# Inverse roots of the squared norms in the local blocks: one GpSimd clamp and one GpSimd power for each tile

## The chip, the cores and the metric

The kernel runs on the 8 cores of one Trainium2 chip. Each core takes one of the 8 sequences of 512 tokens with 128 channels, and works through the whole network alone, with no traffic between cores. The metric is the device time of one launch in microseconds (us), taken of the slowest core. Engines are TensorE (PE), VectorE (DVE), ScalarE (ACT), GpSimd (POOL) and SyncE (SP).

## What is computed

Four sublayers stand one behind the other: a multi-head attention, a feed-forward of two "local attention" layers, a gated delta-rule attention, and a small feed-forward. The change is in the second, whose layer is, cut to what matters:

```python
def l2norm(t):
    return t / jnp.clip(jnp.linalg.norm(t, axis=-1, keepdims=True), 1e-12)

def _layer(x, wqkv, qs, ksc, wo, lg, lb, w1, b1, w2, b2):
    h = shift_token(x)
    q, k, v = jnp.split(h @ wqkv, 3, axis=-1)        # 8 heads of 64 each
    q = l2norm(q) * qs
    k = l2norm(k) * ksc
    q, k = rotary_xpos(q, k)                          # q*cos*scale + rotate_half(q)*sin*scale, k alike
    o = local_attention(q, k, v)                      # windows of 64, own window and the one before
    x = x + o @ wo
    ...                                               # layer norm, gated feed-forward
    return x
```

So each token has 16 inverse norms (8 heads of queries, 8 of keys). The kernel makes the sum of squares of each, clamps it at 1e-24, and needs its power of -1/2. The factor of a key is multiplied into the rotated keys, the factor of a query goes into the scale of the exponential of the softmax.

## The kernel before

The program is written engine by engine, each with its own list of instructions; semaphores order them. It has four blocks with a barrier of all engines between them: attention (0 to 100 us in the profile), local block 0 (100 to 173), local block 1 (173 to 241), and the delta block with the last feed-forward (to the end). In the text "the first block" and "the second block" are the two local ones, both made by `local_block`.

A local block has four tiles t of 128 tokens. For the part up to the softmax the work is:

- TensorE projects queries and keys of tile t into two PSUM banks (`project`). Banks are used in turn, so that tile t waits for the products of tile t-2.
- ScalarE squares them (`square`, tile `sq`). VectorE multiplies them with the rotary tables: `rotate` writes `rot` (128x1024: queries and keys), `rotate_swapped` writes the swapped halves into `swap` (two instructions), which has two buffers, so that tile t waits for the addition of tile t-2. `sum_squares` reduces `sq` into `sums` (128x16). Semaphores: `product`, `squared`, `summed`.
- GpSimd adds `swap` to `rot` (`add_swap`, L1061), waits for the tile's roots, and multiplies the keys by them (`scale`, L1068). Its queue is: for each t, add_swap(t), (roots), scale(t). Then TensorE turns queries and keys (`turn_qk`, L786), ScalarE copies them (`copy_qk`), and TensorE makes the scores (`score`, L813).
- `roots(engine, ..., t)` (L737) is the clamp (L740) and the inverse root. On VectorE `rsqrt_steps` (L104 to L111) makes it in eight instructions: a first guess by integer arithmetic on the bits, and two polishing steps. On GpSimd `rsqrt_plain_steps` (L120 to L129) does it in eleven. Each instruction waits for the one before it, by `link`. Tiles 0, 1, 2 are done by VectorE, ahead of `rotate_swapped(1)`, `maxima(0)` and `maxima(1)`; tile 3 by GpSimd (`POOL_ROOTS = 3`).
- VectorE's `maxima(t)` takes the negated row maxima of the scores (L1126, into `low`) and multiplies them by the query roots (L1127, into `low_scaled`). ScalarE's `exponential(t)` (L996) uses both. VectorE's queue runs: rotate, roots, maxima, rotate_swapped and sum_squares of the tiles in turn, then denominators(0), maxima(2), scale_out(0), denominators(1), copy_out(0), and on to the outputs of the tiles.
- TensorE's queue runs: project 0, 1, the four value projections, project 2, turn_qk(0), score(0), project 3, turn_qk(1), score(1), turn_probs(0), turn_qk(2), weigh(0), score(2), turn_out(0), turn_probs(1), project_out(0), turn_qk(3), weigh(1) and so on. `weigh(0)` (L847) also waits for all products of tile 3.

A power with exponent -1/2 stands in the kernel before, too: the layer norms' roots are made on GpSimd by `rsqrt_power` (L135), on 128x4 values at a time; `minus_half` is a column of -0.5.

## Time and profile before

| | before |
|---|---|
| median of 3 runs, us | 352.17 (350.37 to 353.23) |
| span of the profiled execution, slowest core, us | 339.7 (the other cores 332.4 to 338.9) |
| PE busy | 284.4 us, 84% |
| DVE busy | 211.4 us, 62%, 598 instructions |
| ACT busy | 140.8 us, 41% |
| POOL busy | 96.2 us, 28%, 141 instructions |

The profile is of one execution, on its slowest core. The span reaches from the first to the last instruction; the time of a run also has what lies ahead of and behind them, here some 12.5 us. In the rows a start is in us from the span's start, the second number is the length in us, L is a line of the kernel. Rows of the timeline merge like instructions that follow each other (x8: eight of them). The note in brackets is how long the engine sat idle before, and what ended that. The starts of VectorE's instructions can lie a little ahead of the end of the one before, since they overlap.

### The profile page before, as it was taken

How to read it: one execution, taken by the hardware profiler on the slowest of the kernel's cores; microseconds unless marked ns; L12 is line 12 of the kernel's file. 1: busy time of each engine (PE TensorE's matmuls, PEld its weight loads, DVE VectorE, ACT ScalarE, POOL GpSimd, SP SyncE). 2: the span in 40 equal slices, each digit the busy share in tenths (PEclk: the TensorE clock that was granted, in tenths of full speed). 3: DMA queues.
4: the chain of work that ended last, by engine and by line, in shares of the span. 5: the costliest groups of instructions: out<-in, count | busy, mean ns of one | idle time of the engine just before them, and what ended most of it. 6: DMA issues, size and time to landing. Idle time of an engine off the chain costs nothing. (4 is left out here: it accounts for less than half of the span.)

```text
span 339.7 us, 7397 instructions; the slowest of 8 cores (332.4 to 339.7 us)
## 1 busy us (share of the span) xinstructions
PE 284.4 (84%) x2920; PEld 214.6 (63%) x2920; DVE 211.4 (62%) x598; ACT 140.8 (41%) x279; POOL 96.2 (28%) x141
## 2 busy tenths in 40 slices
PE   5999999999779866887989668799699995873992
PEld 5547666667456445675664446776589995763951
DVE  2476567641156999556539996647489995324634
ACT  2565656565423468451436675612326200101120
POOL 6711114351013557017545462100222500000201
PEclk9976999999978899899798999999687997555797
DMA  4883000000006630000005000000000000000001
GB/s 105 254 297 85 0 3 0 3 3 0 2 0 162 222 82 2 2 2 2 0 0 108 3 2 3 0 2 0 0 2 3 3 0 3 4 4 2 2 0 31
DMA packets 11010, 11.86 MB, mean 35 GB/s; under 512 B 4832, under 2 KB 7776, under 8 KB 10976
## 3 DMA queue, kind: packets, MB, share of 16 engines
q1 hardware_dynamic: 10832, 11.13, 11.6%
q8 instruction: 23, 0.38, 0.5%
q10 hardware_dynamic: 144, 0.26, 0.2%
q14 instruction: 11, 0.09, 0.1%
HBM read 8.77 MB, written 0.26 MB: 27 GB/s over the span
## 5 line engine op out<-in xcount | busy, mean ns | idle before, releaser
L190 PE MATMUL ps<-ident 128*128 128x128 f32 x372 | 53.3, 306 | 8.8 <-DMA ident<-in_ident 3.6
L190 PEld LDWEIGHTS ps<-ident 128*128 128x128 f32 x372 | 50.9, 220 | 10.6 <-issue 6.6
L599 DVE TENSOR_REDUCE a_negm<-ps 128x2 f32<-128x1024 f32 x32 | 38.5, 1222 | 19.2 <-PE ps L320 18.8
L497 ACT ACTIVATE a_prob<-ps 128x512 f32<-128x512 f32 x64 | 34.3, 602 | 11.1 <-PE ps L342 11.1
L342 PE MATMUL ps<-a_qx,a_kz 128*128 128x256 f32 x128 | 25.9, 313 | 1.5 <-ACT a_prob L497 1.0
L996 ACT ACTIVATE b_prob<-ps,b_low_scaled,b_root 128x128 f32<-128x128 f32 x64 | 23.3, 480 | 5.6 <-DVE b_low_scaled L1127 5.6
L342 PEld LDWEIGHTS ps<-a_qx,a_kz 128*128 128x128 f32 x128 | 20.8, 202 | 6.1 <-ACT a_prob L497 3.4
L320 PE MATMUL ps<-a_kz,a_qg 128*128 128x512 f32 x64 | 24.4, 466 | 0.3 <-DVE a_kz L628 0.2
L1061 POOL TENSOR_TENSOR b_rot<-b_rot,b_swap 128x1024 f32<-128x1024 f32 x8 | 18.9, 2366 | 17.1 <-DVE b_swap L1108 17.1
L348 PE MATMUL ps<-a_prob,a_va 128*32 128x256 f32 x256 | 17.9, 385 | 0.0
L766 PE MATMUL ps<-b_wqkv,b_h_in 128*128 128x512 f32 x32 | 15.9, 631 | 0.2 <-ACT b_h_in L1018 0.2
L320 PEld LDWEIGHTS ps<-a_kz,a_qg 128*128 128x128 f32 x64 | 10.8, 210 | 7.2 <-issue 5.9
L135 POOL TENSOR_TENSOR c_norm_y_root<-c_norm_y_var,minus_half 128x4 f32<-128x4 f32 x1 | 1.0, 1007 | 46.5 <-DVE c_norm_y_var L157 46.5
L577 POOL CAST a_m_pad<-a_negm 128x8 bf16<-128x8 f32 x8 | 1.8, 220 | 43.8 <-DVE a_negm L599 37.9
L1084 POOL TENSOR_TENSOR b_y_plus<-y,b_b 128x128 f32<-128x128 f32 x8 | 3.7, 457 | 35.1 <-DVE y L1151 35.1
L863 PE MATMUL ps<-b_wo,b_oT 128*128 128x128 f32 x64 | 10.2, 307 | 4.0 <-DVE b_oT L1113 3.6
L1383 PE MATMUL ps<-c_w_taps,c_xp 128*128 128x256 f32 (+1 forms) x64 | 12.7, 361 | 0.0
L1605 ACT ACTIVATE c_uw<-ps 128x256 f32<-128x256 f32 x4 | 1.5, 384 | 26.7 <-PE ps L1458 26.7
L1097 DVE TENSOR_TENSOR b_rot<-ps,b_direct 128x1024 f32<-128x1024 f32 (+1 forms) x10 | 10.1, 1007 | 3.7 <-PE ps L766 2.9
L863 PEld LDWEIGHTS ps<-b_wo,b_oT 128*128 128x128 f32 x64 | 8.6, 208 | 5.8 <-DVE b_oT L1113 5.5
L1383 PEld LDWEIGHTS ps<-c_w_taps,c_xp 128*128 128x128 f32 x64 | 11.1, 219 | 1.4 <-ACT c_xp L1612 0.4
L1745 DVE TENSOR_TENSOR c_w_eye_u<-c_w_eye_u,c_rank 128x60 f32<-128x60 f32 (+18 forms) x55 | 11.4, 242 | 0.2
(358 smaller groups left out, 629.6 us busy)
## 6 DMA issues: line engine op xcount, KB each, us to landing
b_past<-b_v SPq DMA_DIRECT2D x14, 128.0 KB, 4.0
b_wqkv<-in_b_wqkv SPq DMA_DIRECT2D x2, 768.0 KB, 7.0
c_w_taps<-in_c_taps SPq DMA_DIRECT2D x1, 768.0 KB, 4.6
b_w<-in_b_w SPq DMA_DIRECT2D x2, 341.0 KB, 7.5
b_wo<-in_b_wo SPq DMA_DIRECT2D x2, 256.0 KB, 7.3
b_direct<-in_b_direct SPq DMA_DIRECT2D x2, 256.0 KB, 5.1
b_swap<-in_b_swap SPq DMA_DIRECT2D x2, 256.0 KB, 5.2
a_kz<-a_kg SPq DMA_DIRECT2D x8, 64.0 KB, 2.2
```

The lines of the kernel that those rows point to most:

```text
L190: pe.matmul(m.ps[:, bank, at:at + P], m.ident[:], m.ident[:], start=True, stop=True)
L320: pe.matmul(out, qg[:, g, tile(qt)], kz[:, g, j + i, :], start=True, stop=True).then_inc(s.scored, 1)
L342: last = pe.matmul(ps[:, EX + k % 3, half(i)], kz[:, g, j, tile(2 * pair + i)], qx[:, v, :], start=True, stop=True)
L348: return pe.matmul(ps[rows(j, QUAD), OUT, 0:HALF], va[:, kt, GH * (v // 2) + j, :], prob[:, q % 3, j, half(i)], start=kt == 0, stop=kt == ...
L497: act.activation(prob[:, q % 3, j, :], ps[:, EX + exp_item(e) % 3, :], ACT.Exp).then_inc(s.act_served, 1)
L599: dve.tensor_reduce(negm[:, g, qt, j:j + 2], ps[:, bank:bank + 2, :], AX.X, ALU.max, negate=True).then_inc(s.dve_served, 1)
L766: last = pe.matmul(ps[:, bank + i, :], h_in[:, tile(t)], w.wqkv[:, i * INNER:(i + 1) * INNER], start=True, stop=True)
L863: last = pe.matmul(ps[:, OUT, 0:P], oT[:, c, tile(t)], w.wo[:, c, :], start=c == 0, stop=c == 3)
L996: last = act.activation(prob[:, t % 2, a, c, :], scores(t)[:, at, :], ACT.Exp, bias=low_scaled[:, t % 2, at:at + 1], scale=root[:, t, head ...
L1061: pool.tensor_tensor(rot[:, t, :, :], rot[:, t, :, :], swap[:, t % 2, :, :], ALU.add).then_inc(s.added, 1)
L1383: last = pe.matmul(to, xp[:, at:at + P], w.taps[:, k, columns], start=k == 0, stop=k == TAPS - 1)
L1745: n = up(chain, dve.tensor_tensor(target, target, view, ALU.add))
```

## The change

In both local blocks the roots of all four tiles are made on GpSimd: one clamp and one `tensor_tensor` with the power, on 128x16, between the addition and the scaling of the same tile. VectorE's calls of `roots` and GpSimd's plain steps are gone, with `POOL_ROOTS` and the scratch tile `root_t`. `rsqrt_steps` stays for the feed-forward's norm. Behind the removed lines all line numbers are lower by 14 to 18 (L1061 becomes L1047).

```diff
--- before.py
+++ after.py
@@ -113,20 +113,6 @@
         last.then_inc(done, 1)
     else:
         link(dve, c, last)
-
-
-def rsqrt_plain_steps(pool, c, v, y, t, done):
-
-    link(pool, c, pool.tensor_scalar(y.bitcast(I32), v.bitcast(I32), -0.5, float(MAGIC), ALU.mult, ALU.add))
-    for first, (scale, shift) in ((True, (1.0, -10.0 / 3.0)), (False, (-0.5, 1.5))):
-        link(pool, c, pool.tensor_tensor(t[0], y, y, ALU.mult))
-        link(pool, c, pool.tensor_tensor(t[0], t[0], v, ALU.mult))
-        link(pool, c, pool.tensor_scalar(t[1], t[0], scale, shift, ALU.mult, ALU.add))
-        if first:
-            link(pool, c, pool.tensor_tensor(t[1], t[1], t[0], ALU.mult))
-            link(pool, c, pool.tensor_scalar(t[1], t[1], 0.375, 5.0 * 0.375, ALU.mult, ALU.add))
-            link(pool, c, pool.tensor_tensor(y, y, t[1], ALU.mult))
-    pool.tensor_tensor(y, y, t[1], ALU.mult).then_inc(done, 1)
 
 
 def rsqrt_power(pool, m, ready, done, v, y):
@@ -713,7 +699,7 @@
     prob, pT, oT = sb("prob", [P, 2, 2, 4, P]), sb("pT", [P, 2, 2, 4, P]), sb("oT", [P, 4, S])
     low, low_scaled, rden = (sb(n, [P, 2, H1]) for n in ("low", "low_scaled", "rden"))
     den = sb("den", [P, H1])
-    sums, root, root_t = (sb(n, [P, NT, 2 * H1]) for n in ("sums", "root", "root_t"))
+    sums, root = (sb(n, [P, NT, 2 * H1]) for n in ("sums", "root"))
     f_var, f_root, f_tmp, f_diff = (sb(n, [P, NT]) for n in ("f_var", "f_root", "f_tmp", "f_diff"))
     half_stats, half_mv = sb("half_stats", [P, NT, 2, 6]), sb("half_mv", [P, NT, 2, 2])
 
@@ -726,7 +712,6 @@
     SC = lambda t: 4 if t % 2 == 0 else 0
     scores = lambda t: ps[:, SC(t):SC(t) + 2, :].rearrange("p a (c k) -> p (a c) k", c=4)
     heads = lambda a: a.rearrange("p j (h d) -> p j h d", h=H1)
-    POOL_ROOTS = 3
 
 
     WARM_Y, WARM_IN, WARM_OUT, WARM_FF, WARM_DOWN = 9, 5, (4, 3), 3, 8
@@ -734,11 +719,12 @@
     GATE, VALUE = (0, 1, 2), (3, 4, 5)
     DOWN = (0, 3, 6, 7)
 
-    def roots(eng, count, steps, scratch, t):
-
-        eng.wait_ge(s.summed, t + 1)
-        link(eng, count, eng.tensor_scalar(sums[:, t, :], sums[:, t, :], 1e-24, None, ALU.max))
-        steps(eng, count, sums[:, t, :], root[:, t, :], scratch, s.roots)
+    def roots(pool, t):
+
+        pool.wait_ge(s.summed, t + 1)
+        link(pool, pool_chain, pool.tensor_scalar(sums[:, t, :], sums[:, t, :], 1e-24, None, ALU.max))
+        pool.tensor_tensor(root[:, t, :], sums[:, t, :], m.minus_half[:].to_broadcast([P, 2 * H1]),
+                           ALU.pow).then_inc(s.roots, 1)
 
     with nc.Block() as block:
         @block.sync
@@ -1075,8 +1061,7 @@
             pool.memset(scratch[:], 0.0).then_inc(s.set_pool, 1)
             for t in range(NT):
                 add_swap(t)
-                if t >= POOL_ROOTS:
-                    roots(pool, pool_chain, rsqrt_plain_steps, (root_t[:, 2, :], root_t[:, 3, :]), t)
+                roots(pool, t)
                 scale(t)
             for t in range(NT):
 
@@ -1190,18 +1175,15 @@
             sum_squares(0)
             dve.wait_ge(s.squared, 2)
             rotate(1)
-            roots(dve, chain, rsqrt_steps, root_t[:, 0, :], 0)
             rotate_swapped(1)
             sum_squares(1)
             dve.wait_ge(s.squared, 3)
             rotate(2)
-            roots(dve, chain, rsqrt_steps, root_t[:, 1, :], 1)
             maxima(0)
             rotate_swapped(2)
             sum_squares(2)
             dve.wait_ge(s.squared, 4)
             rotate(3)
-            roots(dve, chain, rsqrt_steps, root_t[:, 0, :], 2)
             maxima(1)
             rotate_swapped(3)
             sum_squares(3)
```

GpSimd's queue in the first block, from the first addition (L1061) on, before:

```order
L1061 TENSOR_TENSOR b_rot<-b_rot,b_swap 128x1024 [waits product_local0]
L1068 TENSOR_TENSOR b_rot<-b_rot,b_root 128x512 [waits added_local0,roots_local0]
L1061 TENSOR_TENSOR b_rot<-b_rot,b_swap 128x1024 [waits product_local0]
L1068 TENSOR_TENSOR b_rot<-b_rot,b_root 128x512 [waits added_local0,roots_local0]
L1061 TENSOR_TENSOR b_rot<-b_rot,b_swap 128x1024 [waits product_local0]
```

There the scaling (L1068) of a tile waits for roots that come from VectorE. For tile 3 the clamp (L740) and the plain steps stand in between; their first rows are:

```order
L1061 TENSOR_TENSOR b_rot<-b_rot,b_swap 128x1024 [waits product_local0]
L740 TENSOR_SCALAR b_sums<-b_sums 128x16 [waits summed_local0]
L120 TENSOR_SCALAR b_root<-b_sums 128x16 [waits pool_local0]
L122 TENSOR_TENSOR b_root_t<-b_root 128x16 [waits pool_local0]
L123 TENSOR_TENSOR b_root_t<-b_root_t,b_sums 128x16 [waits pool_local0]
L124 TENSOR_SCALAR b_root_t<-b_root_t 128x16 [waits pool_local0]
```

Eight more such steps follow before the scaling. The same place now, tiles 0 and 1 (L1047 is the addition, L1054 the scaling):

```order
L1047 TENSOR_TENSOR b_rot<-b_rot,b_swap 128x1024 [waits product_local0]
L725 TENSOR_SCALAR b_sums<-b_sums 128x16 [waits summed_local0]
L726 TENSOR_TENSOR b_root<-b_sums,minus_half 128x16 [waits pool_local0]
L1054 TENSOR_TENSOR b_rot<-b_rot,b_root 128x512 [waits added_local0,roots_local0]
L1047 TENSOR_TENSOR b_rot<-b_rot,b_swap 128x1024 [waits product_local0]
L725 TENSOR_SCALAR b_sums<-b_sums 128x16 [waits summed_local0]
L726 TENSOR_TENSOR b_root<-b_sums,minus_half 128x16 [waits pool_local0]
L1054 TENSOR_TENSOR b_rot<-b_rot,b_root 128x512 [waits added_local0,roots_local0]
```

The clamp (L725) and the power (L726) have moved between addition and scaling in each tile, and the addition of tile 1 stands behind the power of tile 0.

VectorE's queue in the first block before, from the rotation of tile 2 (`b_rot<-ps,b_direct`) to the scaled maximum of tile 0 (`b_low_scaled`):

```order
L1097 TENSOR_TENSOR b_rot<-ps,b_direct 128x1024 [waits squared_local0]
L740 TENSOR_SCALAR b_sums<-b_sums 128x16 [waits summed_local0]
L104 TENSOR_SCALAR b_root<-b_sums 128x16 [waits dve_local0]
L105 TENSOR_TENSOR b_root_t<-b_root 128x16 [waits dve_local0]
L106 TENSOR_TENSOR b_root_t<-b_root_t,b_sums 128x16 [waits dve_local0]
L107 SCALAR_TENSOR_TENSOR b_root_t<-b_root_t 128x16 [waits dve_local0]
L108 SCALAR_TENSOR_TENSOR b_root<-b_root_t,b_root 128x16 [waits dve_local0]
L109 TENSOR_TENSOR b_root_t<-b_root 128x16 [waits dve_local0]
L110 SCALAR_TENSOR_TENSOR b_root_t<-b_root_t,b_sums 128x16 [waits dve_local0]
L111 SCALAR_TENSOR_TENSOR b_root<-b_root_t,b_root 128x16 [waits dve_local0]
L1126 TENSOR_REDUCE b_low<-ps 128x8 [waits scored_local0,roots_local0]
L1127 TENSOR_TENSOR b_low_scaled<-b_low,b_root 128x8 [waits dve_local0]
```

And now, up to the first swapped product of tile 2:

```order
L1082 TENSOR_TENSOR b_rot<-ps,b_direct 128x1024 [waits squared_local0]
L1111 TENSOR_REDUCE b_low<-ps 128x8 [waits scored_local0,roots_local0]
L1112 TENSOR_TENSOR b_low_scaled<-b_low,b_root 128x8 [waits dve_local0]
L1093 TENSOR_TENSOR b_swap<-ps,b_swap 128x16x32 [waits added_local0]
L1093 TENSOR_TENSOR b_swap<-ps,b_swap 128x16x32
```

The nine instructions of the roots are gone; the maxima stand right behind the rotation, with their wait for scores and roots.

## Rows read from the trace of the kernel before

**Rows 1.** The page's head, and its first line of busy times.
```profile
span 339.7 us, 7397 instructions; the slowest of 8 cores (332.4 to 339.7 us)
...
PE 284.4 (84%) x2920; PEld 214.6 (63%) x2920; DVE 211.4 (62%) x598; ACT 140.8 (41%) x279; POOL 96.2 (28%) x141
```

**Rows 2.** Timeline, second block, GpSimd: start, length, engine, line, operation, names, [idle before <-releaser].
```profile
179.83 2.37 POOL L1061 TENSOR_TENSOR b_rot<-b_rot,b_swap 128x1024 f32<-128x1024 f32 x1 [5.31 <-DVE b_swap L1108]
183.98 1.05 POOL L1068 TENSOR_TENSOR b_rot<-b_rot,b_root 128x512 f32<-128x512 f32 x1 [1.78 <-DVE b_root L111]
185.18 2.37 POOL L1061 TENSOR_TENSOR b_rot<-b_rot,b_swap 128x1024 f32<-128x1024 f32 x1 [0.15 <-DVE b_swap L1108]
189.40 1.04 POOL L1068 TENSOR_TENSOR b_rot<-b_rot,b_root 128x512 f32<-128x512 f32 x1 [1.85 <-DVE b_root L111]
...
196.09 1.04 POOL L1068 TENSOR_TENSOR b_rot<-b_rot,b_root 128x512 f32<-128x512 f32 x1 [1.78 <-DVE b_root L111]
...
201.08 0.26 POOL L740 TENSOR_SCALAR b_sums<-b_sums 128x16 f32<-128x16 f32 x1
201.43 0.20 POOL L120 TENSOR_SCALAR b_root<-b_sums 128x16 int32<-128x16 int32 x1
...
204.70 1.04 POOL L1068 TENSOR_TENSOR b_rot<-b_rot,b_root 128x512 f32<-128x512 f32 x1
```

**Rows 3.** Timeline, second block, VectorE.
```profile
189.24 1.22 DVE L1126 TENSOR_REDUCE b_low<-ps 128x8 f32<-128x1024 f32 x1
190.49 0.17 DVE L1127 TENSOR_TENSOR b_low_scaled<-b_low,b_root 128x8 f32<-128x8 f32 x1
190.58 1.28 DVE L1108 TENSOR_TENSOR b_swap<-ps,b_swap 128x512 f32<-128x512 f32 x2
...
202.54 0.17 DVE L1127 TENSOR_TENSOR b_low_scaled<-b_low,b_root 128x8 f32<-128x8 f32 x1
```

**Rows 4.** Timeline, second block, TensorE's matmuls.
```profile
187.65 1.07 PE L813 MATMUL ps<-b_kT,b_qT 64*64 64x128 f32 x32
...
193.14 1.10 PE L813 MATMUL ps<-b_kT,b_qT 64*64 64x128 f32 x32
195.51 1.09 PE L827 MATMUL ps<-ident,b_prob 128*128 128x128 f32 x8 [1.27 <-ACT b_prob L996]
197.19 1.09 PE L786 MATMUL ps<-ident,b_rot 128*128 128x128 f32 x8 [0.58 <-POOL b_rot L1068]
198.65 0.24 PE L847 MATMUL ps<-b_past,b_pT 128*64 128x64 f32 x1 [0.37 <-issue]
```

**Rows 5.** GpSimd's groups by line and form: count | busy us, mean ns | idle before.
```profile
L1068 POOL TENSOR_TENSOR b_rot<-b_rot,b_root 128x512 f32<-128x512 f32 x8 | 8.4, 1044 | 11.2 <-DVE b_root L111 11.1
...
L135 POOL TENSOR_TENSOR b_norm_root<-b_norm_var,minus_half 128x4 f32<-128x4 f32 x2 | 2.0, 1022 | 18.4 <-DVE b_norm_var L157 18.4
...
L122 POOL TENSOR_TENSOR b_root_t<-b_root 128x16 f32<-128x16 f32 x4 | 0.9, 217 | 0.3
...
L1279 POOL TENSOR_SCALAR c_w_rest<-c_w_mix 128x4 f32<-128x4 f32 x1 | 0.2, 203 | 3.6 <-ACT c_w_mix L1052 3.6
```

**Rows 6.** Timeline: GpSimd (one row) and VectorE (two), ends of the first and second block.
```profile
155.73 3.86 POOL L1267 TENSOR_TENSOR c_w_taps<-c_w_taps,c_w_w 128x384 f32<-128x384 f32 x4
...
157.73 0.92 DVE L1240 TENSOR_TENSOR b_f_var<-b_f_var,b_f_diff 128x4 f32<-128x4 f32 x1
...
225.99 0.16 DVE L1240 TENSOR_TENSOR b_f_var<-b_f_var,b_f_diff 128x4 f32<-128x4 f32 x1
```

**Rows 7.** Timeline, first block: GpSimd's first addition, VectorE's scaled maximum of tile 2.
```profile
109.64 2.37 POOL L1061 TENSOR_TENSOR b_rot<-b_rot,b_swap 128x1024 f32<-128x1024 f32 x1 [5.50 <-DVE b_swap L1108]
...
132.57 0.17 DVE L1127 TENSOR_TENSOR b_low_scaled<-b_low,b_root 128x8 f32<-128x8 f32 x1
```

**Rows 8.** Timeline, TensorE: output projection of tile 0 in either block.
```profile
135.32 2.08 PE L863 MATMUL ps<-b_wo,b_oT 128*128 128x128 f32 x8
...
205.29 1.16 PE L863 MATMUL ps<-b_wo,b_oT 128*128 128x128 f32 x8 [0.39 <-DVE b_oT L1113]
```

## The prediction

> **What bounds the kernel now.** I read the page's head first: the profiled execution spans 339.7 us on its slowest core [rows 1]; the median of the runs is 352.17 us, so some 12.5 us lie around the span, and I add the change in the span to 352.17. The trace ends its chain of waits at the last barrier between blocks, so it says nothing of the two local blocks; but each block ends at a barrier of all engines, and what a block loses is lost to the end. So the timelines of GpSimd, VectorE and TensorE inside a local block decide. I read the second block, from 174 us, with the first one (from 100 us) as a second sample.
>
> There the reader is to see a chain that runs tile by tile. GpSimd adds the swapped half (2.37 us), waits for the tile's roots, and scales the keys with them (1.05 us) [rows 2]. TensorE's transposes of tile 2 at 197.19 wait for that scaling, which began at 196.09 and ended at 197.13 [rows 2, 4]. Scores, maxima, exponentials follow. GpSimd idles for 5.31 us ahead of the first addition and for 1.78 us ahead of most scalings, because VectorE makes the roots. VectorE does them between its own products, nine small instructions to a tile; from the end of the first addition at 182.20 to the first scaling at 183.98 pass 1.78 us [rows 2]. In tile 3 GpSimd makes the roots itself, from its clamp at 201.08 to its scaling at 204.70, 3.62 us. That detour is off the path: what releases ScalarE's exponentials of tile 2 is VectorE's scaled maximum, at 202.54 and 0.17 long, so done at 202.71 [rows 3]. I take the end of this instruction, "the mark", as the measure of the stage. The mark of the first block is 132.57 + 0.17 = 132.74 [rows 7]. Everything that follows it (exponentials 2, output tile 0, tiles 1 to 3) is queued behind it.
>
> **What the change removes.** VectorE loses nine instructions for each of tiles 0, 1, 2. But what frees VectorE helps only where VectorE's own queue ends the wait. Tile 2's transposes (197.19) stand on TensorE's queue behind the transposes of tile 0's probabilities, at 195.51 for 1.09 us, so until 196.60 [rows 4]. If tile 2's keys were ready early, the gain would be 197.19 - 196.60 = 0.6 us at most. So the removal by itself is worth at most 1.2 us over both blocks. TensorE's other waits of this stretch are behind its own projections and ScalarE's copies, which do not change.
>
> **What it adds.** To each of the eight tiles a clamp and a power of 128x16 on GpSimd, between the addition and the scaling. The clamp starts at 201.08, lasts 0.26, and the next instruction starts at 201.43: 0.35 with the wait [rows 2]. The gap behind it, 0.09 us, I take for each wait of GpSimd on itself; behind a scaling it is 185.18 - 185.03 = 0.15. The price of the power, p, isn't in the trace at this size. The same operation at 128x4 takes 1.02 us; a plain one takes 0.20 at 128x4 and 0.22 at 128x16 [rows 5]. The power's own work at four columns is then 1.02 - 0.20 = 0.82, or 0.205 a column. Two bounds: if all of it belongs to the instruction and not to its columns, p is 1.02 + 0.02 = 1.04; if it goes by columns, p = 0.20 + 16 x 0.205 = 3.48. I take 3.48. A plain operation's columns cost 0.8 us for 512 (1.04 against 0.22), some 1.6 ns each, so loading and storing is nothing here and 0.82 us must be arithmetic of the power, which a program has to do for each column. The value halfway, 2.3, stays inside the range.
>
> By the Trainium skill, GPSIMD Engine Reference, section 3.1, an elementwise instruction has a fixed dispatch cost and then about 2.6 cycles per element; by that figure twelve more columns would be 0.03 us, an estimate, and the time would come out as in the third rival below. The trace shows no power at another width, so it can't decide.
>
> **The sum in the second block.** The first addition ends at 179.83 + 2.37 = 182.20, as before [rows 2]. Clamp at 182.29, power 0 from 182.64 to 186.12, scaling 0 from 186.21 to 187.26 (before: 183.98). From one power to the next GpSimd then needs 3.48 + 0.09 + 1.05 + 0.15 + 2.37 + 0.09 + 0.35 = 7.58 us. The scalings of before stand 5.42 and 6.69 apart (183.98, 189.40, 196.09) [rows 2]. So GpSimd becomes the engine that is waited for. Power 1 runs from 190.22 to 193.70.
>
> **A second cost, the wait of VectorE for GpSimd.** In the first block four GpSimd products of 128x384 run back to back from 155.73 to 159.59. VectorE's sum of two SBUF tiles of four columns, at 157.73 beside them, takes 0.92 us and ends at 158.65; the third product ends at 155.73 + 3/4 x 3.86 = 158.63. The same sum in the second block, with GpSimd idle, takes 0.16 [rows 6]. So a small VectorE instruction between SBUF tiles stands still until the GpSimd instruction beside it is done. The Trainium skill, SBUF — State Buffer, section "SBUF: two separate sides", has the rule: VectorE instructions with two SBUF inputs and GpSimd instructions take one pair of ports in turn, and hold it for a whole instruction. By that rule the mark of each tile waits for the power; the trace agrees for plain products and shows no such pair with a power.
>
> The scaled maximum reads two SBUF tiles, the maxima and the roots. Before, it never met a running GpSimd instruction of length: it lasts 0.17 [rows 3]. Now it does, by GpSimd's own rhythm. Scores 0 ended at 187.65 + 1.07 = 188.72, 4.74 behind the start of scaling 0 [rows 2, 4]; now at 190.95. The reduction starts 0.1 later and the scaled maximum 1.25 behind that (189.24 to 190.49, [rows 3]), at 192.30. Power 1 runs until 193.70, so it ends at 193.72, 1.3 us late. Behind it on VectorE stand the swapped products of tile 2 (1.28 us, started 0.08 ahead of the end), done at 194.92, and for these GpSimd waits with addition 2: at 195.00, when scaling 1 (193.79 to 194.84) has just let it go. Power 2: 197.81 to 201.29. Scores 1 end 193.14 + 1.10 - 189.40 = 4.84 behind scaling 1, at 198.63; scaled maximum ready at 199.98, held until 201.31. Swapped products 3 done at 202.51, addition 3 at 202.59 to 204.96, power 3 from 205.40 to 208.88.
>
> Tile 2's transposes start at 202.49 behind scaling 2 (201.38 to 202.43) and end at 203.58. The weighing of tile 0 follows at once. From its start at 198.65 [rows 4] to the scaled maximum at 202.54 passed 3.89 us, so this would be ready at 207.49. Power 3 holds it until 208.90. Before: 202.71. The second block loses 6.19 us.
>
> **The first block.** Its first addition ends at 109.64 + 2.37 = 112.01 [rows 7]. The same 208.90 - 182.20 = 26.70 us behind it give 138.71 against 132.74: 5.97 us. Nothing behind the mark is bought back: scaling 3 now ends 1.1 us behind the mark and before ended 3.0 behind it (204.70 + 1.05 against 202.71), but the transposes of tile 3 stand behind other TensorE work. Sum: 6.19 + 5.97 = 12.2 us, so 352.17 + 12.2 = **364.3 us**, a span of 351.9.
>
> **Rivals.**
> - *The power doesn't hold VectorE.* If GpSimd lets the ports go while it computes, only the rhythm is left: scaling 2 starts at 190.93 + 3p = 201.37, the mark ends 6.28 later at 207.65. Losses 4.94 and 4.72, together 9.7: 361.8 us. For it: a power computes long and moves little. Against: the held step of [rows 6] ended with the GpSimd instruction to 0.02 us.
> - *A price between the bounds.* Without the hold both blocks lose 6p - 11.2, with it 8p - 15.7 from p = 2.2 on. At p = 3.0 that is 8.3 with the hold (360.5); at 2.45 it is 3.5 without and 3.9 with it (about 355.9), the edge of 1%.
> - *The price belongs to the instruction.* p = 1.04, no slower than before, and the other side of my forecast. Scaling 2 would come at 190.93 + 3.12 = 194.05, ahead of 196.09; TensorE's queue limits the gain to the 1.2 us above, 351.0 us. It decides below p = 1.87, where 6p - 11.2 is nil. For it: plain operations hardly grow from 4 to 16 columns. Against: 0.82 us at four columns is far more than any plain instruction's fixed part.
> - *TensorE's clock.* Longer waits could cost the clock. Eight matmuls of the output projection took 2.08 us in the first block at 135.32, behind such a wait, and 1.16 in the second [rows 8]. Two such stretches more would be about 2 us on top: 366.3.
>
> **How the numbers follow.** Main case with the price by column and the hold: 0.48, of which 0.08 with the lower clock. No hold: 0.15. A price between: 0.17. A fixed price: 0.20. 1% of this kernel is 3.5 us, about what a measurement of it can tell from no change. The fixed price ends within 1%, but for 0.03 that may lie below; from the middle case I take 0.02 (p under 2.45) to the same side. So faster 0.03, within 1% 0.19, slower 0.78. The range leaves out most of the fixed price and what is above p = 4.0 (8 x 4.0 - 15.7 = 16.3): 354 to 368.5 us. The likeliest case's own range, p from 3.2 to 3.7, is 362 to 366.5.
>
> **What would show it.** The power of 128x16: 3.5 us or 1.0, with scalings some 7.6 us apart. The scaled maxima of tiles 0 to 2: 1.3 to 1.5 us long in place of 0.17, ending with a power; if they stay at 0.17, the hold is wrong. The mark at about 139 and 215 us (the second block starts 6 us later). GpSimd busy 96 us before; now plus 8 x (0.26 + 3.48) less the twelve small steps twice (5.2): about 121. VectorE's 54 small instructions gone. A power near 1 us makes the prediction wrong at its largest term.

## The result, and the profile after

| | before | after |
|---|---|---|
| median of 4 runs, us | 351.54 (350.37 to 353.23) | 358.42 (357.97 to 358.98) |
| ratio after / before | | 1.021 (95%: 1.013 to 1.030) |
| span of the profiled execution, slowest core | 339.7 | 356.8 |
| granted TensorE clock of that core | 0.88 | 0.81 |
| PE / DVE / ACT / POOL busy | 284.4 / 211.4 / 140.8 / 96.2 | 302.5 / 203.2 / 141.8 / 115.3 |
| mark, us behind the end of the first addition, block 1 / 2 | 20.73 / 20.51 | 23.44 / 23.53 |

The kernel is 6.9 us slower, where 12.2 were forecast. The range held the time, the likeliest case's own range (362 to 366.5) did not. The head of the page, and its line of busy times:

```profile
span 356.8 us, 7335 instructions; the slowest of 8 cores (346.9 to 356.8 us)
PE 302.5 (85%) x2920; PEld 227.6 (64%) x2920; DVE 203.2 (57%) x544; ACT 141.8 (40%) x279; POOL 115.3 (32%) x133
```

VectorE's 54 instructions are gone (598 to 544) and GpSimd works 19 us more. The first trap is the span: it grew by 17.1 us, the time by 6.9. The run that was profiled took 358.63 us, so only 1.8 us lie around its span. The "12.5 us around the span" of the prediction came from laying the median of the runs beside a profiled execution that was itself some 10 us faster (339.7 + 1.8 = 341.5 against 352.17), at a higher granted clock. More on that below.

GpSimd's groups by line and form (count | busy us, mean ns | idle before) give the price of the power:

```profile
L726 POOL TENSOR_TENSOR b_root<-b_sums,minus_half 128x16 f32<-128x16 f32 x8 | 23.4, 2926 | 0.7
...
L725 POOL TENSOR_SCALAR b_sums<-b_sums 128x16 f32<-128x16 f32 x8 | 2.1, 259 | 0.1
```

2.93 us, not 3.48. The timeline of GpSimd in the second block (start, length; answers to [rows 2]):

```profile
194.40 2.92 POOL L726 TENSOR_TENSOR b_root<-b_sums,minus_half 128x16 f32<-128x16 f32 x1
197.41 1.04 POOL L1054 TENSOR_TENSOR b_rot<-b_rot,b_root 128x512 f32<-128x512 f32 x1
198.41 2.36 POOL L1047 TENSOR_TENSOR b_rot<-b_rot,b_swap 128x1024 f32<-128x1024 f32 x1
200.74 0.25 POOL L725 TENSOR_SCALAR b_sums<-b_sums 128x16 f32<-128x16 f32 x1
201.07 2.92 POOL L726 TENSOR_TENSOR b_root<-b_sums,minus_half 128x16 f32<-128x16 f32 x1
204.07 1.04 POOL L1054 TENSOR_TENSOR b_rot<-b_rot,b_root 128x512 f32<-128x512 f32 x1
```

In this stretch no idle time is left on GpSimd: from one power to the next pass 201.07 - 194.40 = 6.67 us, where the scalings of before stood 5.42 and 6.69 apart. So the engine has become the one that is waited for, as the prediction's rhythm says, at 6.67 in place of 7.58. VectorE's scaled maxima of tiles 0, 1, 2 in the same block (answer to [rows 3]):

```profile
196.78 0.17 DVE L1112 TENSOR_TENSOR b_low_scaled<-b_low,b_root 128x8 f32<-128x8 f32 x1
...
203.62 0.17 DVE L1112 TENSOR_TENSOR b_low_scaled<-b_low,b_root 128x8 f32<-128x8 f32 x1
...
210.65 0.17 DVE L1112 TENSOR_TENSOR b_low_scaled<-b_low,b_root 128x8 f32<-128x8 f32 x1
```

The one at 203.62 runs in the middle of the power of 201.07 to 203.99, and the one at 196.78 inside that of 194.40 to 197.32. Both take 0.17 us. The hold of VectorE by the power did not happen. In the three profiles of the changed kernel (this one, after_again and after_third) 87 scaled maxima begin and end inside a power, and every one takes 0.17 us.

TensorE's granted clock is the third thing to read, in the windows of the second block (columns: stretch, length, busy time and instructions of PE, PEld, DVE, ACT, POOL, then the granted clock, DMA share, GB/s):

```profile
196.00:200.00 4.00, 2.98 (x12) 1.40 (x10) 3.96 (x6) 1.74 (x3) 3.92 (x3) 0.81 0.00 0
...
204.00:208.00 4.00, 3.36 (x51) 2.53 (x48) 3.44 (x5) 3.07 (x6) 3.84 (x4) 0.81 0.00 0
208.00:212.00 4.00, 1.79 (x38) 1.51 (x37) 2.58 (x4) 3.03 (x10) 3.72 (x2) 0.81 0.01 4
212.00:216.00 4.00, 4.00 (x22) 3.64 (x21) 3.01 (x6) 2.67 (x7) 0.13 (x1) 0.57 0.00 0
```

This core runs at 0.81 in every window of 4 us from 184 to 212, and falls to 0.57 behind the one in which TensorE is busy least (1.79 of 4 us). Cores of either kernel stand at 0.81 in some executions and at 1.00 in others, both with lower stretches in between, so two profiles can't be laid side by side without looking at the clock first.

### The profile page after: what moved, and what is told of

Its sections match the earlier page's. It is cut to its first block and busy times, and to the rows that moved or that the text cites. A ratio compares the mean times of both kernels' runs of the same rounds, so it can differ in the third digit from the quotient of the medians.

```text
span 356.8 us, 7335 instructions; the slowest of 8 cores (346.9 to 356.8 us)
## 1 busy us (share of the span) xinstructions
PE 302.5 (85%) x2920; PEld 227.6 (64%) x2920; DVE 203.2 (57%) x544; ACT 141.8 (40%) x279; POOL 115.3 (32%) x133
## 5 line engine op out<-in xcount | busy, mean ns | idle before, releaser
L176 PE MATMUL ps<-ident 128*128 128x128 f32 x372 | 56.3, 318 | 8.5 <-DMA ident<-in_ident 3.6
L176 PEld LDWEIGHTS ps<-ident 128*128 128x128 f32 x372 | 53.9, 231 | 10.3 <-issue 6.2
L726 POOL TENSOR_TENSOR b_root<-b_sums,minus_half 128x16 f32<-128x16 f32 x8 | 23.4, 2926 | 0.7
L1047 POOL TENSOR_TENSOR b_rot<-b_rot,b_swap 128x1024 f32<-128x1024 f32 x8 | 18.9, 2366 | 11.7 <-DVE b_swap L1093 11.7
L1111 DVE TENSOR_REDUCE b_low<-ps 128x8 f32<-128x1024 f32 x8 | 9.8, 1224 | 15.7 <-PE ps L799 12.5
L752 PE MATMUL ps<-b_wqkv,b_h_in 128*128 128x512 f32 x32 | 17.4, 683 | 0.0
L772 PEld LDWEIGHTS ps<-ident,b_rot 128*128 128x128 f32 x64 | 9.2, 169 | 9.4 <-POOL b_rot L1054 9.4
L772 PE MATMUL ps<-ident,b_rot 128*128 128x128 f32 x64 | 10.9, 328 | 4.9 <-POOL b_rot L1054 4.9
L1082 DVE TENSOR_TENSOR b_rot<-ps,b_direct 128x1024 f32<-128x1024 f32 (+1 forms) x10 | 10.1, 1008 | 8.3 <-ACT b_sq L958 4.7
L849 PE MATMUL ps<-b_wo,b_oT 128*128 128x128 f32 x64 | 12.1, 349 | 3.1 <-DVE b_oT L1098 3.1
L1365 PE MATMUL ps<-c_w_taps,c_xp 128*128 128x256 f32 (+1 forms) x64 | 14.1, 391 | 0.2 <-ACT c_xp L1594 0.2
## 6 DMA issues: line engine op xcount, KB each, us to landing
b_w<-in_b_w SPq DMA_DIRECT2D x2, 341.0 KB, 7.4
```

Source lines behind the costliest of these rows:

```text
L176: pe.matmul(m.ps[:, bank, at:at + P], m.ident[:], m.ident[:], start=True, stop=True)
L726: pool.tensor_tensor(root[:, t, :], sums[:, t, :], m.minus_half[:].to_broadcast([P, 2 * H1]), ALU.pow).then_inc(s.roots, 1)
L752: last = pe.matmul(ps[:, bank + i, :], h_in[:, tile(t)], w.wqkv[:, i * INNER:(i + 1) * INNER], start=True, stop=True)
L772: last = pe.transpose(ps[:, bank, tile(c)], rot[:, t, j, tile(c)], m.ident[:])
L1047: pool.tensor_tensor(rot[:, t, :, :], rot[:, t, :, :], swap[:, t % 2, :, :], ALU.add).then_inc(s.added, 1)
L1365: last = pe.matmul(to, xp[:, at:at + P], w.taps[:, k, columns], start=k == 0, stop=k == TAPS - 1)
```

## Comparing at equal clock

Every run lists span and mean granted clock of each core. Pooled over the runs of the study the cores fall into bands. A core of the kernel before spans 334.8 us at a clock of 0.918 and 344.9 at 0.842, so 10.1 us go with 0.076 of clock. This is more than the whole change is worth. So I compare within bands (mean span in us, number of cores in brackets, spread of single cores some 2 us):

| kernel | clock 0.90 and above | clock 0.83 to 0.86 |
|---|---|---|
| before | 334.8 (140) | 344.9 (108) |
| after | 340.7 (52) | 348.1 (86) |
| e2_cheap | 331.6 (21) | 345.5 (32) |
| e3_more | 347.3 (5) | 355.8 (3) |
| e4_tile3 | 334.6 (24) | 344.9 (21) |
| e5_tiles23 | 338.9 (9) | 347.1 (15) |
| e7_fill | 338.5 (38) | 353.3 (18) |
| e8_fill_before | 333.8 (34) | 345.4 (29) |

The change costs 5.9 us on a core at high clock and 3.2 on a core at the lower one. Most runs end with a core at the lower clock or below it. Below 0.83 lie 30 cores of the kernel before (354.6 us) and 34 of the changed one (357.0 us), both at 0.809 in the mean, so there the change costs some 2.4 us, with single cores further apart than in the bands. The slowest core of each of the four runs in the table of the result is among those 34 (356.2 to 357.2 us at 0.809 to 0.813). So the 6.9 us are more than the change costs at an equal clock; the rest goes with the clock of these launches, and whether the change has a part in that clock is not settled. One caution on the bands: a stretch of low clock behind a wait lowers the mean clock of its core too, so a comparison at equal mean clock can hide some of what the change costs by such stretches.

## Experiments

**The change again (after_again).**

> The changed kernel, unchanged, beside the kernel before on one chip. Rhythm theory: GpSimd's power of 128x16 (2.93 us) sets the pace of the tiles, and the marks (end of the scaled maximum of tile 2, counted from the end of the first addition) come 2.7 and 3.0 us later than before in the two blocks, 5.7 us together; the time is 5.5 to 7 us above before at the same TensorE clock. Clock rival: the longer waits of TensorE lower its clock, which then costs another 2 us or more; then the cores of this kernel show a lower granted clock than those of the kernel before in the same round, and at equal clock the spans differ by under 5 us.

Measured: 364.11 us (6 runs) against 359.23 of the kernel before (11 runs, 346.23 to 362.96) on a second chip, +4.9. The sign holds. Scaled maxima are held in this kernel, but not by the power. GpSimd and VectorE on core 0, first block:

```profile
114.01 2.92 POOL L726 TENSOR_TENSOR b_root<-b_sums,minus_half 128x16 f32<-128x16 f32 x1
117.01 1.04 POOL L1054 TENSOR_TENSOR b_rot<-b_rot,b_root 128x512 f32<-128x512 f32 x1
```
```profile
115.85 1.22 DVE L1111 TENSOR_REDUCE b_low<-ps 128x8 f32<-128x1024 f32 x1 [4.11 <-PE ps L799]
117.10 0.97 DVE L1112 TENSOR_TENSOR b_low_scaled<-b_low,b_root 128x8 f32<-128x8 f32 x1
```

The scaled maximum starts behind the power, inside the plain scaling, and ends at 118.07, when that ends (118.05). So it is the plain instruction that holds. In the three profiles of this kernel 26 of 192 scaled maxima last longer than 0.2 us; every one of them runs beside a scaling and ends with it, to 0.03 us.

**The price by width (e1_widths).** The kernel before, with powers of six widths on GpSimd while VectorE makes the feed-forward's roots:

```diff
+ for i, n in enumerate((32, 16, 8, 4, 2, 1)):
+     pool.tensor_tensor(ladder[i + 1][:, 0:n], ladder[0][:, 0:n],
+                        m.minus_half[:].to_broadcast([P, n]), ALU.pow).then_inc(s.climbed, 1)
```

> The kernel before, with six more powers on GpSimd into spare tiles near the end of the second local block (behind the fourth output row's sum with the bias), of 32, 16, 8, 4, 2 and 1 columns, on a constant. Price by column with a fixed part (from 1.008 us at 4 and 2.926 at 16 columns): 0.37 + 0.16 n, so 5.48, 2.93, 1.65, 1.01, 0.69 and 0.53 us. Price of the instruction by steps of 16 columns: 32 columns 5.8, and 8 nearer 1.0. The power of 32 columns runs beside VectorE's twelve steps on four columns. If a power holds VectorE as the plain products of 128x384 did, the first of those steps with two SBUF inputs takes up to 4 us; if it holds for each of its accesses only, the steps stay at 0.16 to 0.2 us.

GpSimd's groups by form, core 3:

```profile
L1093 POOL TENSOR_TENSOR b_ladder<-b_ladder,minus_half 128x32 f32<-128x32 f32 x1 | 5.4, 5441 | 0.0
L1093 POOL TENSOR_TENSOR b_ladder<-b_ladder,minus_half 128x16 f32<-128x16 f32 x1 | 2.9, 2905 | 0.0
...
L1093 POOL TENSOR_TENSOR b_ladder<-b_ladder,minus_half 128x8 f32<-128x8 f32 x1 | 1.6, 1633 | 0.0
...
L1093 POOL TENSOR_TENSOR b_ladder<-b_ladder,minus_half 128x4 f32<-128x4 f32 x1 | 1.0, 1006 | 0.0
...
L1093 POOL TENSOR_TENSOR b_ladder<-b_ladder,minus_half 128x2 f32<-128x2 f32 x1 | 0.7, 695 | 0.0
L1093 POOL TENSOR_TENSOR b_ladder<-b_ladder,minus_half 128x1 f32<-128x1 f32 x1 | 0.6, 554 | 0.0
```

From 32 to 4 columns the price falls by (5.441 - 1.006) / 28 = 0.158 us a column, and 1.006 - 4 x 0.158 = 0.37 us are left over. The price goes by columns, but the fixed part is nearly twice the 0.20 of a plain instruction. VectorE's small steps between SBUF tiles (start, length) beside the first of these powers, which runs 5.44 us from 227.65:

```profile
229.53 0.17 DVE L1247 TENSOR_TENSOR b_f_var<-b_f_var,b_f_diff 128x4 f32<-128x4 f32 x1
...
231.12 0.16 DVE L111 SCALAR_TENSOR_TENSOR b_f_root<-b_f_tmp,b_f_root 128x4 f32<-128x4 f32 x1
```

All of them take 0.15 to 0.17 us. The power holds nothing.

**The same place with plain products (e6_plain).** Four products of 128x384 stand where the powers stood:

```diff
+ for i in range(4):
+     pool.tensor_tensor(ladder[i + 1][:, :], ladder[0][:, :],
+                        m.minus_half[:].to_broadcast([P, 384]), ALU.mult).then_inc(s.climbed, 1)
```

> The kernel before with four plain products of 128x384 into spare tiles where the run with the widths had its powers, so beside VectorE's twelve small steps of the second block. Hold by plain instructions alone: here the steps with two SBUF inputs stand still until a product ends, three of them by 0.3 to 0.8 us, and the feed-forward's root comes 1.5 to 3 us later than beside the power of 32 columns. If the first block's long steps had another reason (the loads, the weights' tile), all stay at 0.16 to 0.2 us.

GpSimd and VectorE, core 5:

```profile
231.38 3.18 POOL L1093 TENSOR_TENSOR b_ladder<-b_ladder,minus_half 128x384 f32<-128x384 f32 x4
```
```profile
233.07 0.73 DVE L1245 SCALAR_TENSOR_TENSOR b_f_diff<-b_f_diff 128x4 f32<-128x4 f32 x1
233.83 0.75 DVE L1247 TENSOR_TENSOR b_f_var<-b_f_var,b_f_diff 128x4 f32<-128x4 f32 x1
234.62 0.17 DVE L104 TENSOR_SCALAR b_f_root<-b_f_var 128x4 int32<-128x4 int32 x1
```

The first of these steps ends at 233.80 and the second at 234.58, 0.8 us apart as the products are (3.18 / 4), the last product ending at 234.56. The third, behind the products, takes 0.17. On core 3 of the same run, where it still runs beside a product, it takes 0.76 as well, though it reads one SBUF tile only. With e1 this settles it: the same VectorE steps in the same place are held by a plain product of 0.8 us and not by a power of 5.4 us.

**The power's cost taken away (e2_cheap).** The changed kernel with a subtraction in place of the power and a clamp at 1 from above, so that the softmax gets roots that are not the reference's; counts and shapes stay.

```diff
-        link(pool, pool_chain, pool.tensor_scalar(sums[:, t, :], sums[:, t, :], 1e-24, None, ALU.max))
+        link(pool, pool_chain, pool.tensor_scalar(sums[:, t, :], sums[:, t, :], 1.0, None, ALU.min))
-                           ALU.pow).then_inc(s.roots, 1)
+                           ALU.subtract).then_inc(s.roots, 1)
```

> The changed kernel with a subtraction in place of the power, 128x16 on GpSimd at the same place (about 0.22 us), and a clamp from above at 1.0 in place of the one from below; the roots are not inverse roots here, the rest is as before. It shows what is left of the change when the power costs nothing. Rhythm theory: the loss is gone, and the marks come 0 to 0.6 us earlier than in the kernel before; time 0 to 1.2 us under before. If the moved order itself (addition of the next tile behind the roots) costs something, it stays above before.

Measured: 352.61 us against 359.23 of the kernel before in the same session (8 and 11 runs, both with wide scatter), and in the bands -3.2 us at high clock, +0.6 at the lower. VectorE and TensorE in the second block, core 4, clock 1.00:

```profile
179.86 1.23 DVE L1111 TENSOR_REDUCE b_low<-ps 128x8 f32<-128x1024 f32 x1 [1.29 <-PE ps L799]
...
192.70 0.17 DVE L1112 TENSOR_TENSOR b_low_scaled<-b_low,b_root 128x8 f32<-128x8 f32 x1
```

The first addition ended at 173.85, so the mark comes 192.87 - 173.85 = 19.02 us behind it; on a full-clock core of the kernel before it comes 20.43 behind. So with roots that cost next to nothing on GpSimd the move gains 1.4 us in a block, not 0.6: the first scaling starts 0.61 us behind the addition in place of 1.78, and VectorE now waits 1.29 us for the scores of tile 0, where before it came to them late (scores done at 188.72, reduction at 189.24 in [rows 3]). It also says that all of the loss comes with the power's own time.

**A longer power (e3_more).** A second power of 128x4 ahead of each.

```diff
+        pool.tensor_tensor(spare[:, t, 0:4], sums[:, t, 0:4],
+                           m.minus_half[:].to_broadcast([P, 4]), ALU.pow)
```

> The changed kernel with one more power of 128x4 into a spare tile ahead of each tile's power of 128x16: 1.01 us and a gap of some 0.05 more on GpSimd for each tile. Rhythm theory: the mark stands behind three powers, so each block loses 3 x 1.05 = 3.2 us more, 6.3 together: 12 to 13 us above the kernel before. If only one power of a block were on the path: 2 us more; with all four: 8.4 more.

Measured: 376.81 us (5 runs), and in the bands, with few cores (5 and 3), 6.6 and 7.7 us above the changed kernel; at high clock that is 12.5 above the kernel before, within the 12 to 13 expected. In a block three powers stand ahead of the mark; each costs 1.04 us more and the rhythm is 7.65 (202.72 - 195.07 between scalings). Three times 0.98 in each of two blocks are 5.9 us. The rest shows in the scaled maximum of tile 2, which now falls into a scaling (GpSimd and VectorE, core 3):

```profile
210.35 1.04 POOL L1056 TENSOR_TENSOR b_rot<-b_rot,b_root 128x512 f32<-128x512 f32 x1
210.45 0.97 DVE L1114 TENSOR_TENSOR b_low_scaled<-b_low,b_root 128x8 f32<-128x8 f32 x1
```

This mark comes 211.42 - 183.01 = 28.41 us behind the first addition, 3.9 later than on a full-clock core of the changed kernel (24.49, below), though its scaling of tile 2 starts only 2.9 later.

**The power for some tiles only (e4_tile3, e5_tiles23).** The kernel before, with the power for tile 3, or for tiles 2 and 3; VectorE keeps the others.

```diff
+    POWER = (3,)        # e5_tiles23: (2, 3), and VectorE's roots of tile 2 gone
...
+        if t in POWER:
+            eng.tensor_tensor(root[:, t, :], sums[:, t, :], m.minus_half[:].to_broadcast([P, 2 * H1]),
+                              ALU.pow).then_inc(s.powered, 1)
```

> The kernel before with one part of the change alone: tile 3's roots by the power on GpSimd in place of the plain steps (2.93 + 0.35 against 3.62 us), tiles 0 to 2 on VectorE as before. Rhythm theory: tile 3's roots are off the path to the mark, so nothing changes, marks 20.4 to 21.5 us behind the first addition as before, time within 0.3% of before. If a power on GpSimd cost something wherever it stands (ports, clock), about a quarter of the loss would show, 1.3 to 1.7 us.

> The kernel before with the power for tiles 2 and 3, VectorE's nine instructions gone for tile 2 alone. Rhythm theory, reckoned from the rows of before: the clamp and the power stand behind the third addition and end some 1.5 us after VectorE's steps did, of which 0.4 are won back at the weighing of tile 0, so the mark comes 1.0 to 1.2 us later in each block, the time about 2.2 us above before. If the loss came by the sum of all tiles' powers alike, it would be half of 5.2, also some 2.6; if it came from tiles 0 and 1 alone, nil.

Measured: 348.03 and 354.03 us against 350.67 (8 runs). In the bands e4 is the kernel before to 0.2 us: tile 3 is off the path with either way of making its roots. e5 costs 4.1 us at high clock and 2.2 at the lower; 2.2 were expected, so at high clock the expectation was too low. On a full-clock core its mark comes 23.19 us behind the first addition, 2.76 more than before, from one power. Its scaling of tile 2 starts 198.88 - (181.05 + 2.37) = 15.46 behind the first addition; in [rows 2] it is 196.09 - 182.20 = 13.89. That is 1.6 us. The rest of the 2.8 falls into a stretch of low clock: this core stands at 0.80 from 200 to 202 and at 0.50 from 202 to 204, and its scores of tile 2 take 1.73 us in place of 1.10. The last runs below take up such stretches. So most of the loss at high clock (4.1 of 5.9 us) needs no rhythm over many tiles: one power ahead of one scaling on the path is enough.

**TensorE kept busy in its waits (after_third, e7_fill, e8_fill_before).** On full-clock cores the clock falls behind a wait. TensorE of the changed kernel, after_third, core 0, second block, transposes of tiles 1 and 2, and the windows there:

```profile
192.03 1.09 PE L772 MATMUL ps<-ident,b_rot 128*128 128x128 f32 x8 [1.55 <-POOL b_rot L1054]
...
198.69 1.97 PE L772 MATMUL ps<-ident,b_rot 128*128 128x128 f32 x8 [0.95 <-POOL b_rot L1054]
```
```profile
196.00:200.00 4.00, 2.40 (x14) 2.17 (x15) 3.97 (x6) 1.77 (x4) 3.92 (x3) 0.78 0.00 0
200.00:204.00 4.00, 3.58 (x70) 2.71 (x68) 0.89 (x3) 3.74 (x10) 3.92 (x3) 0.79 0.02 4
```

The eight transposes of tile 2 take 1.97 us in place of 1.09, behind waits of 2.12, 1.55, 1.27 and 0.95 us. The granted clock of that core is 0.50 from 199 to 201, which is 1.2 GHz in place of 2.4. The edit puts matmuls whose result nobody reads ahead of the waits; e8 has the last part alone, on the kernel before.

```diff
+            FILL, FILL_OUT = (10, 6, 4, 0), 12      # e8_fill_before: (0, 0, 0, 0), 12
-                 pe.wait_ge(s.scaled, t + 1)
...
+                keep_warm(m, pe, TQ, FILL[t])
+                pe.wait_ge(s.scaled, t + 1)
...
+                if t == 0:
+                    keep_warm(m, pe, TQ, FILL_OUT)
```

> The changed kernel once more, on the chip on which the next two run, so that they have it beside them. At equal granted clock both theories want its cores some 3.5 to 5.5 us longer than those of the kernel before (cores at 0.90 and above: 340 against 335 us; at 0.83 to 0.86: 349 against 345). On the clock: so far 82% of its cores ran below 0.86, of the kernel before 59%. If the longer waits of TensorE lower the clock, that stays so here (75% or more against 60%); if the clock is only the chip's own, the shares come out alike.

> The changed kernel, with matmuls whose result nobody reads put on TensorE's queue ahead of its longer waits of a local block (10, 6 and 4 ahead of the transposes of tiles 0, 1 and 2, 12 ahead of the output transposes of tile 0). Theory that waits cost the clock: the stretches at about 0.6 behind the waits go, the eight transposes behind them take about 1.1 us in place of up to 2.0, the cores that run at the high clock end 1 to 2 us earlier than those of the changed kernel (339 against 340.5), and the mean clock of all cores does not fall. Rival that the clock has nothing to do with the waits: no difference at all within 0.5 us, or a lower mean clock, since TensorE works more, and 1 to 3 us more. The GpSimd rhythm of 6.68 us stays in either case.

> The kernel before, with 12 such matmuls ahead of the output transposes of tile 0 in each local block, where its trace shows the eight matmuls of the output projection at 2.08 us in the first block and 1.16 in the second. Theory that the wait costs the clock: 1.1 both times, and about 1 us less over the launch at equal clock (345 to 344). Rival: nothing, within 0.5 us either way, or more time with more work of TensorE.

Measured on one chip: before 347.77 (17 runs), after_third 350.82 (14 runs, +3.1), e7_fill 355.02 (7 runs), e8_fill_before 348.19 (8 runs). In this batch 48% of the cores of the changed kernel ran below 0.86 and 35% of those of the kernel before. That is a smaller gap than before it, and doesn't decide whether the change itself lowers the clock of a whole launch. e7_fill on core 0, TensorE and windows of the same stretch:

```profile
193.54 1.06 PE L176 MATMUL ps<-ident 128*128 128x128 f32 x8
194.65 1.09 PE L775 MATMUL ps<-ident,b_rot 128*128 128x128 f32 x8
```
```profile
196.00:200.00 4.00, 4.00 (x80) 3.53 (x76) 2.21 (x5) 3.46 (x10) 3.92 (x3) 1.00 0.02 4
```

With the wait filled the transposes take 1.09 and the window stands at 1.00. The mark comes 22.95 us behind the first addition on this core, on after_third's core 0 it is 24.49. On three of the eight cores a low stretch remains in the second block and the mark stays at 24.49; in the first block one remains on six of them, with marks at 24.4 against 22.8 on the other two. At high clock e7 ends 2.1 us ahead of the changed kernel (338.5 against 340.7), as the theory wants. At the lower clock it ends 5.2 us behind it (353.3 against 348.1), and since the slowest core counts, the launch is 4.2 us longer. No profile fell on such a core, so where these 5.2 us go is open. In e8 the projection of tile 0 took 1.16 us in the first block on all eight cores; before it took 1.16 on two of them and 1.39 to 2.08 on the other six. At high clock the cores gain the 1.0 us expected, at the lower clock they lose 0.5, and the medians differ by +0.4. The place is repaired and the launch gains nothing. Neither kernel beats the one before.

## Why the prediction was right in sign, and where its sum failed

The sum can be gone through term by term on a full-clock core, where the second block is cleanest. There the mark moved from 20.43 to 24.49, by 4.06 us; the prediction had 6.19.

1. **The price of the power: mis-sized.** The step took the whole 0.82 us above a plain instruction as going by columns (p = 0.20 + 16 x 0.205 = 3.48). It is 0.37 + 16 x 0.158 = 2.90, in the kernel 2.93. Three powers stand ahead of the mark, so this is 3 x 0.55 = 1.65 us too much in a block. The choice between the bounds, by columns and not per instruction, was right; by its value 2.93 belongs to the rival "A price between the bounds", which had 0.17. A 0.20 of a plain operation is not the fixed part of another operation; of that no row of before spoke.
2. **The hold of VectorE by the power: wrong.** It was worth 6.19 - 4.94 = 1.25 us in the second block. The rule of the Trainium skill, SBUF — State Buffer, section "SBUF: two separate sides", makes the pair of ports an exclusive lock for the whole instruction. For plain GpSimd instructions the runs agree (0.73 and 0.75 beside a product, 0.97 beside a scaling). For the power they do not (0.16 beside 5.44 us), and the measurement decides. [Rows 6] showed a plain product only; the prediction said so and gave "no hold" a chance of 0.15. It was the right branch.
3. **The rhythm: right in kind, a little long.** The prediction's row of seven terms with p = 2.93 gives 7.03; measured are 6.67. It counted each length and each gap in full, where an instruction starts some hundredths ahead of the end of the one before (a scaling of 1.04 is followed after 1.00). The largest piece, 0.20 of the 0.36, is the gap behind the scaling: the 0.15 that it took for GpSimd's own is in [rows 2] a wait for VectorE's swapped products; in the changed kernel the additions follow the scalings without a wait. Up to the scaling of tile 2 this is 0.75 us too much: it starts 16.77 us behind the first addition (197.59 - 180.82, core 0 of after_third) in place of 190.93 - 182.20 + 3 x 2.93 = 17.52.
4. **TensorE's clock: a rival that came true with the wrong branch.** It had 0.08, as an addition to the hold, and 2 us for both blocks. With the wait filled the mark is at 22.95, without it at 24.49: 1.5 us in this block, of which some 0.2 are the last scaled maximum, which falls into a scaling and takes 0.35. It is shown in the second block; the first varies more, 24.2 to 25.7 against 20.4 to 21.5 before. Waits of equal length do not always do it. Of the kernel before, the prediction showed the projection at 2.08 us "behind such a wait" and at 1.16 in the second block, but the same wait stands a few groups ahead of both:

```profile
133.40 0.65 PE L857 MATMUL ps<-ident,b_o 128*128 128x128 f32 x4 [2.21 <-DVE b_o L1145]
...
203.37 0.66 PE L857 MATMUL ps<-ident,b_o 128*128 128x128 f32 x4 [2.21 <-DVE b_o L1145]
```

The granted clock behind the first is 0.62 and 0.52 (134 to 138), behind the second it stays at 1.00.

Together 6.19 - 1.65 - 1.25 - 0.75 + 1.5 = 4.0, measured 4.06. Three errors to one side and one to the other. With the price measured, the rival without the hold would have read 6 x 2.93 - 11.2 = 6.4 us, 358.6 on the prediction's 352.17. That it comes near 358.4 is in part luck: its rhythm was too long by what the clock then cost, and the 6.9 us themselves hold more than the 2.4 to 5.9 us that the change costs at an equal clock. The stated range, 354 to 368.5, was wide enough for all of this. (By its own 8p - 15.7 the likeliest case's range ends at 366.1, not 366.5; nothing hangs on it.)

5. **The removal, at most 1.2 us: too low.** e2_cheap gives 1.4 us in the second block at full clock, about twice that over both (3.2 in the band), and nothing at the lower clock. The step looked at tile 2's transposes alone, and missed that VectorE was late for the maxima of tiles 0 and 1 as well. It costs the forecast nothing, as the power is the longer way. The 5.31 us that GpSimd idles ahead of the first addition were not the roots' doing either, as the prediction had it: in [rows 2] they end with the swapped products, and they are still 5.72 in the changed kernel.
6. **From the marks to the end.** I take the 8 cores of the profile before against the six of after_again and after_third that stand at 1.00 in their second block outside the low stretches behind waits. From the first addition to VectorE's first step on the feed-forward's variance the means go from 44.4 to 48.4 us in the first block and from 43.5 to 47.3 in the second, together 7.8. Yet the spans of these cores differ by 5.3 (335.7 to 341.0). From the second block's end of this measure to the end of the launch the kernels have the same instructions, and took 113.7 us before and 112.1 after; the stretches ahead of either block give the other 0.9. So in these profiles 1.6 us less pass behind the blocks, where the prediction had "nothing behind the mark is bought back". That the change buys them is not shown: e8_fill_before, with the change not in it, needs 112.5, and single cores of the kernel before vary from 113.0 to 114.5.
7. **The expected signs.** GpSimd busy 121 was expected, 115.3 came: 8 x 0.55 = 4.4 of the 5.7 is the power's price. The marks were expected at 139 and 215 and came at 135.6 and 210.8.

At the lower clock the change costs less, 3.2 us. There TensorE's own work takes longer (transposes 1.27 in place of 1.09) and covers more of GpSimd's rhythm. The marks of e6_plain's four cores at 0.843 to 0.850, whose blocks are those of before up to the added products, come 21.1 to 22.4 and 21.7 to 22.8 behind the first addition (means 21.5 and 22.2); on the ten profiled cores of the changed kernel in that band 23.4 to 24.7 and 23.5 to 24.8 (means 24.1 and 23.9). So the marks move by 2.6 and 1.7 us there, against 4.1 in a block at full clock. What sets the 0.81 of such cores in the first place, these runs can't tell: they occur with every kernel of the study.

## What to carry to other kernels

Two instructions in place of nine are no saving when one of them computes for 2.9 us on an engine that stands between two others: count the rhythm of the engine that receives the work (here 6.67 us a tile against 5.4 to 6.7 before) before counting what the other engine sheds. A price for a size that isn't in the trace is taken from the same operation at two sizes; where only one size is there, both ends belong in the range, as a neighbour's fixed part can be off by half. And compare spans of profiles only with their granted clocks beside them: here 0.076 of clock was worth more than the change.

## What the runs showed of the hardware that I had not expected

- A GpSimd power in float32 takes 0.37 us and 0.158 us a column of 128 partitions (5.44 us at 32 columns). By the Trainium skill, GPSIMD Engine Reference, section 3.1, an elementwise instruction takes about 2.6 cycles an element, and the prediction's 0.03 us for twelve more columns was worked out from it. Here they cost 1.9 us, so for the power the measurement decides.
- A power leaves VectorE's small steps between SBUF tiles alone (0.16 us beside one of 5.44, 0.17 in all 87 cases inside one of 2.93); plain products and scalings hold them until they end (0.73 to 0.97).
- Filling TensorE's waits raised the clock behind them and brought the cores at high clock 2.1 us, but cost cores at the lower clock 5.2 us.
